# Attention with batches 1 to 3 prepared inside it, row maxima over pairs of banks, and PV in the middle of a round

### Which function is being tuned?

```python
x = x + attn(_layernorm(x, axis=-1), ln_w, ln_b, wq, wk, wv, wo)      # x: (4, 1024, 128) float32
x = x + moe(_layernorm(x, axis=-1), rw, rb, w1, b1, w2, b2, ...)      # 8 experts, unchanged here

def attn(x, w, b, wq, wk, wv, wo):                                     # 16 heads of 8
    y = layernorm(x) * w + b
    q, k, v = (einsum('bsd,hde->bhse', y, m) for m in (wq, wk, wv))
    scores = einsum('bhse,bhte->bhst', q, k) / sqrt(8) + causal        # -inf above the diagonal
    weights = softmax(scores, axis=-1)
    out = einsum('bhst,bhte->bshe', weights, v).reshape(4, 1024, 128) @ wo
    return out + x
```

### What was edited?

Only batch 0 is prepared ahead of attention. Six half-batches (batches 1 to 3) are prepared during the first two groups of each of the first three batches: GpSimd normalises and splits, TensorE transposes and multiplies, ScalarE copies. Row scores come in units of two heads in two neighbouring banks, which one maximum of VectorE reads; the causal mask is added by TensorE, with one more 128-column product for each diagonal piece. Row pairs, the turned maxima, the turned outputs and the preparation share two places of two banks each (a ring); column scores keep three banks and PV has one. The prologue is 24 + 15 pairs. The maxima are turned by one transpose, not eight. PV of a round is issued after its second column score. All loops over groups are unrolled.

```diff
+def row_units(tiles):
+
+    wide = [(qt, False, hs) for qt in range(tiles // 2, tiles) for hs in range(2)]
+    last = [(qt, True, hs) for hs in range(2) for qt in sorted(range(tiles), key=lambda t: -(t % 4))]
+    out = []
+    while wide or last:
+        out += last[:1] + wide[:1] + last[1:2]
+        wide, last = wide[1:], last[2:]
+    return out
...
+def attention_plan(rounds, units, groups, HG, G):
+
+
+    NR, NU = len(rounds), len(units)
+
+    def rows(j, u0, u1):
+        return [("row", j, u) for u in range(u0, u1)] if j < groups else []
+
+    ring = rows(0, 0, NU) + rows(1, 0, FIRST_TURN) + [("turn", 0)] + rows(1, FIRST_TURN, LEAD)
+    slots = {None: range(len(ring))}
+    ends = [max(k for k, r in enumerate(rounds) if r[0] == qh) for qh in range(2)]
+    sizes = {"yt": 500, "q": 700, "k": 700, "v": 400, "out": 1000, "turn": 0}
+
+    def cost_of(x):
+        return 2 * unit_width(units[x[2]]) + 150 if x[0] == "row" else sizes[x[0]]
+
+    for i in range(groups):
+        work = rows(i + 1, LEAD, NU) + rows(i + 2, 0, BEFORE_TURN)
+        work += [("turn", i + 1)] * (i + 1 < groups) + rows(i + 2, BEFORE_TURN, LEAD)
+        e = prepared_in(i, G)
+        if e is not None and e < 2 * (groups // G - 1):
+            for at, kind in ((4, "yt"), (7, "q"), (9, "k"), (11, "v")):
+                work.insert(at, (kind, e))
+        full = sum(cost_of(("row", 0, u)) for u in range(NU)) + sum(cost_of(x) for x in work if x[0] != "row") + 2 * sizes["out"]
+        cost = []
+        for k in range(NR):
+            for h in range(HG):
+                cost.append(rounds[(k + AHEAD) % NR][3] + 150 + (2 * rounds[k][3] if h == 0 else 0))
+        whole, spent, done, at = sum(cost), 0, 0, 0
+        for k in range(NR):
+            for h in range(HG):
+                begin = len(ring)
+                if i > 0 and (k, h) == (1, 2):
+                    ring.append(("out", i - 1, 1))
+                    done += sizes["out"]
+                if (k, h) == (ends[0] + 2, 0):
+                    ring.append(("out", i, 0))
+                    done += sizes["out"]
+                spent += cost[HG * k + h]
+                while at < len(work) and (done + cost_of(work[at]) / 2) * whole <= spent * full:
+                    ring.append(work[at])
+                    done += cost_of(work[at])
+                    at += 1
+                if (k, h) == (NR - 1, HG - 1):
+                    ring += work[at:]
+                slots[i, k, h] = range(begin, len(ring))
+    slots["end"] = range(len(ring), len(ring) + 1)
+    ring.append(("out", groups - 1, 1))
+    return ring, slots
...
+                def normalise(e):
+
+                    b, u = e // 2 + 1, e % 2
+                    if e > 0:
+                        wait_apart(pool, s_yt, e, s_passed_pool)
+                    for t in range(CH):
+                        at = u * CH + t
+                        last = pool.tensor_scalar(y[:, t], tokens[:, b, at], scale[:, 1, b, at:at + 1], offset[:, 1, b, at:at + 1],
+                                                  ALU.mult, ALU.add)
+                    last.then_inc(s_y, 1)
+                    for t in range(CH):
+                        at = u * CH + t
+                        last = pool.tensor_scalar(tokens[:, b, at], tokens[:, b, at], scale1[:, b, at:at + 1],
+                                                  offset[:, 0, b, at:at + 1], ALU.mult, ALU.add)
+                    last.then_inc(s_scaled, 1)
...
+                def row_piece(buf, j, u):
+
+                    g = j % G
+                    qt, last, hs = units[u]
+                    n = unit_width(units[u])
+                    k0 = (qt + 1) * P - n if last else 0
+                    for x in range(2):
+                        h, bank = 2 * hs + x, psum[:, 2 * buf + x]
+                        if last:
+                            pe.matmul(bank[:, n - P:n], identb[:], triangle[:], start=True, stop=False, skip_group_check=True)
+                        piece = pe.matmul(bank[:, 0:n], QS[0:STACK, g, h, qt * P:(qt + 1) * P],
+                                          KS[0:STACK, g, h, k0:k0 + n], start=not last, stop=True, skip_group_check=True)
+                    piece.then_inc(s_rows, 1)
+
+                def turn_maxima(buf, j):
+                    pe.wait_ge(s_negm, j + 1)
+                    pe.transpose(psum[0:MROWS, 2 * buf].bitcast(BF16)[:, 0:P], negm[:, j % 2].rearrange("p c h t -> p (c h t)"),
+                                 identb[:]).then_inc(s_mturn, 1)
...
+                def prepare_piece(buf, kind, e):
+
+                    bank = psum[:, 2 * buf]
+                    if kind == "yt":
+                        pe.wait_ge(s_y, e + 1)
+                        for t in range(CH):
+                            last = pe.transpose(bank[:, t * P:(t + 1) * P], y[:, t], ident[:])
+                        last.then_inc(s_yt, 1)
+                    elif kind == "v":
+                        for t in range(CH):
+                            last = pe.matmul(bank[:, t * P:(t + 1) * P], yT[:, t * P:(t + 1) * P], wv_s[:], start=True, stop=True)
+                        last.then_inc(s_v, 1)
+                    else:
+                        pe.wait_ge(s_yT, e + 1)
+                        pe.matmul(bank, (wq_s if kind == "q" else wk_s)[:], yT[:], start=True, stop=True).then_inc(s_prod, 1)
...
+                def fill(n):
+
+                    x = ring[n]
+                    if n >= 2:
+                        before = ring[n - 2]
+                        if before[0] == "row":
+                            pe.wait_ge(s_max, before[1] * NU + before[2] + 1)
+                        elif before[0] == "turn":
+                            pe.wait_ge(s_mrow, before[1] + 1)
+                        elif before[0] == "out":
+                            pe.wait_ge(s_norm, 2 * before[1] + before[2] + 1)
+                        elif before[0] == "yt":
+                            pe.wait_ge(s_yT, before[1] + 1)
+                        elif before[0] == "v":
+                            pe.wait_ge(s_vw, before[1] + 1)
+                        else:
+                            pe.wait_ge(s_part1, 2 * before[1] + (before[0] == "k") + 1)
+                    if x[0] == "row":
+                        if x[2] == 0:
+                            pe.wait_ge(s_ld[x[1] % G], 16 * NLD * (x[1] // G + 1))
+                        row_piece(n % 2, *x[1:])
+                    elif x[0] == "turn":
+                        turn_maxima(n % 2, x[1])
+                    elif x[0] == "out":
+                        turn_out(n % 2, *x[1:])
+                    else:
+                        prepare_piece(n % 2, *x)
...
+                for i in range(GROUPS):
                     for k in range(NR):
+                        j, r = divmod(i * NR + k + AHEAD, NR)
                         for h in range(HG):
+                            if j < GROUPS:
+                                col(j, r, h)
+                            if h == 1:
+                                values(i, k)
+                            for n in slots[i, k, h]:
+                                fill(n)
...
+                def evac(i, qh):
+                    act.wait_ge(s_pv, i * NR + ends[qh] + 1)
+                    act.activation(osum[:, qh], outs, ACT.Copy).then_inc(s_oevac, 1)
...
+                def maxima(buf, j, u):
+
+                    qt, last, hs = units[u]
+                    n = unit_width(units[u])
+                    c = cand[:, j % 2, qt, 2 * hs:2 * hs + 2, 0 if last else 1]
+                    pair = psum[:, 2 * buf:2 * buf + 2, 0:n]
+                    dve.wait_ge(s_rows, j * NU + u + 1)
+                    dve.reduce_max(c, pair, AX.X).then_inc(s_max, 1)
+
+                def join(j):
+
+                    dve.wait_ge(s_max, (j + 1) * NU)
+                    dve.tensor_reduce(negmax[:, j % 2].rearrange("p h t -> p t h"), cand[:, j % 2], AX.X, ALU.max,
+                                      negate=True).then_inc(s_whole, 1)
```

More of the change, by code:

```diff
@@ L42, in attention_plan @@
             rounds.append((qh, kt, q0, (qh + 1) * half - q0))
[L44 to L85, removed]
-    return out
+    return rounds
@@ L110, in build @@
     assert D == P and H * HD == P and S % 512 == 0
[L112 to L120, removed]
+    rounds = attention_rounds(S)
+    units = row_units(T)
+    ring, slots = attention_plan(rounds, units, B * G, HG, G)
+    NR, NU = len(rounds), len(units)
     diag = [r for r, (qh, kt, q0, n) in enumerate(rounds) if kt * P == q0]
@@ L270, in prepare @@
         rest = sb("rest", [P, 2, 2, W])
+        mask = sb("mask", [P, P])
         s_x = [sem(f"s_x{b}") for b in range(B)]
@@ new lines, in _ @@
+                x_0 = tokens[:, 0]
+                for u in range(2):
+                    pool.wait_ge(s_y[u], 1)
+                wait_apart(pool, s_scale1, 1, s_passed_pool)
```

(220 more changed lines are left out.)

611 lines of the change are left out of this document (220 added, 391 removed).

### What did one profiled run look like?

The page is one execution under the profiler, slowest core; times in us unless marked ns, Lnnn a source line. Parts: engine busy times, 40 slices in busy tenths (PEclk is TensorE's granted clock), DMA queues, the critical chain, the costliest instruction groups (busy, mean ns, idle before and its releaser), DMA issues. The chain is left out here.

```text
span 822.5 us, 16398 instructions
## 1 busy us (share of the span) xinstructions
PE 690.5 (84%) x4324; PEld 317.9 (39%) x4324; DVE 549.6 (67%) x1766; ACT 460.6 (56%) x1002; POOL 223.7 (27%) x329
## 2 busy tenths in 40 slices
PE   0744397999999989999979999999987879968984
PEld 0522022333333333333323333333323856845763
DVE  3998397888888868888868888888600758211222
ACT  1454003777777747767757777767875545334430
POOL 8557000122121121121121221221222001761454
PEclk9966555999999989999999999999998859997997
DMA  6233522010210110211210101100081500433530
GB/s 112 78 142 132 177 85 85 24 52 26 68 52 27 67 59 18 72 36 38 72 41 36 61 23 61 63 11 2 2 210 35 124 1 19 155 134 123 148 105 22
DMA packets 65323, 57.50 MB, mean 70 GB/s; under 512 B 31569, under 2 KB 58962, under 8 KB 62928
## 3 DMA queue, kind: packets, MB, share of 16 engines
q1 hardware_dynamic: 54080, 48.08, 19.1%
q0 software_dynamic: 2560, 6.03, 2.0%
q10 hardware_dynamic: 8592, 2.30, 1.3%
HBM read 34.65 MB, written 21.64 MB: 68 GB/s over the span
## 5 line engine op out<-in xcount | busy, mean ns | idle before, releaser
L818 ACT ACTIVATE probs<-psum 128x512 f32<-128x512 f32 (+3 forms) x768 | 323.5, 499 | 148.1 <-PE psum L728 144.8
L707 PE MATMUL psum<-KS,QS 72*128 72x512 bf16 (+3 forms) x768 | 245.6, 350 | 36.2 <-PEq L293 22.2
L872 DVE CUSTOM_DVE_ANT_0 psum<-psum,causal 128x128 f32<-128x128 f32 (+3 forms) x512 | 246.2, 504 | 39.5 <-PE psum L707 38.3
L728 PE MATMUL psum<-QS,KS 128*128 128x512 bf16 (+3 forms) x768 | 235.3, 334 | 9.4 <-ACT probs L818 5.2
L876 DVE TENSOR_REDUCE firstmax<-psum 128x1 f32<-128x512 f32 x256 | 176.0, 687 | 52.6 <-PE psum L707 52.1
L743 PE MATMUL psum<-probs,VS 128*32 128x512 f32 (+3 forms) x1536 | 166.8, 506 | 8.1 <-issue 7.4
L685 POOL TENSOR_SCALAR_AFFINE_SELECT probs<-probs 128x512 f32<-128x512 f32 x128 | 81.2, 634 | 320.5 <-ACT probs L818 320.5
L728 PEld LDWEIGHTS psum<-QS,KS 128*128 128x128 bf16 x768 | 73.1, 98 | 190.6 <-ACT probs L818 135.9
L707 PEld LDWEIGHTS psum<-KS,QS 72*128 72x128 bf16 x768 | 74.7, 99 | 132.4 <-DVE rowmax L872 43.2
L872 DVE DVE_READ_ACCUMULATOR2_ANT rowmax<- 128x1 f32 x512 | 72.1, 141 | 0.6
L1237 POOL DMA_INDIRECT sorted_rows<-rowbuf,slot x32 | 31.5, 985 | 69.3 <-DVE slot L1460 59.9
(11 more groups left out here) (160 smaller groups left out, 612.2 us busy)
## 6 DMA issues: line engine op xcount, KB each, us to landing
QS<-q_parts SPq DMA_DIRECT2D x48, 192.0 KB
KS<-k_parts SPq DMA_DIRECT2D x48, 192.0 KB
sorted_rows<-empty SPq DMA_DIRECT2D x1, 4112.0 KB, 17.9
w_s<-in_L_ffn_w_dram SPq DMA_DIRECT2D x16, 256.0 KB, 4.4
VS<-v_columns SPq DMA_DIRECT2D x16, 236.0 KB
q_parts<-parts SPq DMA_DIRECT2D x8, 384.0 KB, 2.6
k_parts<-parts SPq DMA_DIRECT2D x8, 384.0 KB, 3.3
v_columns<-vwin SPq DMA_DIRECT2D x8, 334.0 KB, 3.7
```

Source lines behind the costliest of these rows:

```text
L707: pe.matmul(rows[buf][:, 0:w], QS[0:STACK, g, h, qt * P:(qt + 1) * P], KS[0:STACK, g, h, c * 512:c * 512 + w], start=True, stop=True).then ...
L728: pe.matmul(cols[c % COLS][:, 0:n], KS[:, g, h, kt * P:(kt + 1) * P], QS[:, g, h, q0:q0 + n], start=True, stop=True).then_inc(s_cols, 1)
L818: act.activation(probs[:, r % 4, h, 0:n], cols[(r * HG + h) % COLS][:, 0:n], ACT.Exp).then_inc(s_exp, 1)
L872: dve.tensor_tensor_reduce(tile, tile, causal[:, 512 - n:], 1.0, MASKED, ALU.add, ALU.max, rowmax[:, w, qt, h:h + 1]).then_inc(s_max, 1)
```

### What were the times without the change?

| | |
|---|---|
| profiled execution | 824.7 us, span 822.5 us |
| TensorE (PE) busy, whole span | 690.5 us (84%) |
| VectorE (DVE) busy | 549.6 us (67%) |
| ScalarE (ACT) busy | 460.6 us (56%) |
| GpSimd (POOL) busy | 223.7 us (27%) |
| 100 to 580 us | PE 455.17, DVE 399.86, ACT 314.56, POOL 91.55 of 480 us; granted clock 0.94 |
| weight loads of the column scores | idle before them 190.6 us, of which 135.9 until ScalarE's exponentials |
| weight loads of the row scores | idle before them 132.4 us, most until VectorE's maxima |

### What was expected?

TensorE and VectorE were taken to share the bound. From 824 us, 42 gained in front and 12 added (25 of 75 us new TensorE work, less some 13) gave 794 us, range 752 to 840.

### Faster or slower?

The changed kernel takes 982.4 us (median of four runs, 969.3 to 989.4) where the kernel before took 824.45 us in the same comparison: 1.18 times as long (95% interval 1.172 to 1.188). The ratio is taken from the two faster runs, 969.3 and 976.5 us, because the two at 988.3 and 989.4 us count as slow runs, at a mean granted clock of 0.83 beside 0.85 and 0.84. The profiled execution has a span of 974.7 us against 822.5.

The account below looks back on a forecast made before the run.

Parts of the forecast that it names:

- The path of the sum: Whole kernel: 824 us, less 42 in front, plus 12 in the column stage, where a third of 75 us TensorE work lands.
- The start: Ahead of the first column score: three batches' preparation moved away saves 40 us, prologue pairs a few more; 42 us gained.
- The preparation: Column stage: six half-batches cost TensorE some 4.1 us each, 25 us in all, with a third of new work landing.
- The mask products: Column stage: 32 a group on TensorE at 0.126 us each, less seven transposes saved; about 50 us in all.
- 13 us back by shorter waits and loop ends: Column stage: pair maxima and PV's middle place shorten TensorE's weight-load waits and loop ends go; some 13 us back.
- The other side, 857 us: Column stage: two ring places let no wait be filled, so TensorE takes all 75 us; 857 us, slower given 0.18.

### Why was the prediction wrong?

The forecast was 794 us (752 to 840) and faster, the kernel took 982.4 us. The main cause is one that the forecast had no term for: **in the changed kernel a group's keys, queries and values are loaded two groups ahead instead of three, so the load begins in the very group whose row scores need it.** It runs about 20 us (issued at 244.94, ready at 264.64), the row scores stand 9 us after its start, and TensorE stops up to 10.3 us in 13 groups, 89.2 us in all; after such a stop its granted clock was 0.52 for 6.4 us. With the loads put back three groups ahead (at a batch's first group behind its stores) and nothing else changed, the kernel took 882.0 us, 100 us less by the medians and 82 us between the nearest runs. With only the loads of the kernel before made two groups ahead, that one went from 823.9 to 967.9 us. Both ways the load's place carries the larger part of the 158 us.

- *The path of the sum: the step that failed.* The forecast added busy times of TensorE and asked how much of them would be hidden; it put waits for loads at nothing, without saying so. The new order of the load queue (two groups ahead, and behind the stores at a batch's first group) was in the change, but was never held against the load's own duration. In the kernel before the same load is issued a group ahead of the one that first reads it, and costs nothing.
- *Preparing inside attention makes the load late by itself.* A batch's last half is prepared and stored in the group in which, three groups ahead, its first group should be loaded. With the loads early for all other groups, three stops of 22.1 us in all were left, and around one of them two groups took 42 and 39 us instead of 32. With that wait taken away as well, the kernel took 849.8 us: a further 32 us less.
- *The start: 42 us forecast, 38.1 measured.* The mechanism was right. The first row score came 36.9 us earlier (58.9 against 95.9 us, 40 had been reckoned), but the prologue behind it shrank by 1.1 us only (37.5 against 38.6), not by a few: in both kernels it runs at a granted clock of 0.50.
- *The preparation: 25 us reckoned and a third of it allowed; 23 measured by the medians* (849.8 us with it, 826.7 without, both with all loads early) and 29 by the two profiled executions (844.7 and 815.6). All of it was on the path, and it was priced too low: at the full clock a group with a half-batch took 37.45 us where a plain one took 32.0, so 5.4 us each where 4.1 had been reckoned.
- *The mask products: 50 us reckoned at 0.126 us each (less the transposes saved), 15 measured* (a plain group took 32.0 us with them and 31.07 without, 0.03 us each). The row that priced them, eight transposes in 1.01 us, was read in the prologue, where the granted clock was 0.50. In a group of the kernel before, at 1.00, the same eight took 0.61 us, 0.076 us each:

```profile
156.74 0.61 PE L715 MATMUL psum<-identb,negm 128*12 128x128 bf16 x8
```

  At that price 32 products are 2.4 us a group (an estimate), still more than the 0.93 us that a group lost by them. Leaving them out of the changed kernel gave 986.8 us in one run, no gain.
- *13 us back by shorter waits and loop ends.* Not shown. VectorE's busy time did fall (549.6 to 474.0 us), but a plain group at the full clock takes 32.0 us without preparation or late loads, where one of the kernel before took 30.4 to 30.7:

```profile
189.00 1.96 SPq L622 DMA_DIRECT2D QS<-mrow  x3
219.37 1.96 SPq L622 DMA_DIRECT2D QS<-mrow  x3
250.05 1.94 SPq L622 DMA_DIRECT2D QS<-mrow  x3
```

  A new stop of 1.4 us came with the single transpose of the maxima, which waits for GpSimd's split: 24.8 us in 16 stops where nothing was prepared. The forecast has no term for it. Without it and the mask products some 29.7 us a group would be left (32.0 less 1.4 and 0.93, an estimate), so the 13 us may stand behind it; no run took the stop away.
- *The other side, 857 us.* The forecast's way to a slower kernel was a TensorE with no idle time in which the new work could be hidden. TensorE was the reverse of that: it was busy 84% of the span before and 77% after. The slower outcome came from a transfer.

The steps from 982.4 down, by the medians: 100 us the loads, 32 us the wait behind the stores, 23 us the preparation; what is left, 826.7 us, is 1.0045 times the kernel before (1.0015 to 1.0074), though it leaves out the preparation of three batches. What PV's place, the pairs and the stop at the turned maxima did one by one was not measured.

The Trainium skill's page "DMA: Bandwidth & Descriptors", under "Rules for kernel authors", advises to issue a DMA early, compute, and wait on its semaphore late; the run with the loads back three groups ahead agrees, with its 100 us. The Trainium skill's page "TensorE: Matmul & The Clock Gate", under "HAM oscillation — how this bites in real kernels", describes a kernel whose TensorE waits for a transfer in every tile and so begins each tile at the lower clock; the trace agrees, with 0.52 behind a stop of 10.24 us.

### What carries over to other kernels?

When a stage is moved or merged, write down for each transfer when it is issued, how long it runs and when its first reader stands, in the new order. A load that cost nothing before says only that it had slack, and engine busy times say nothing of how much. If the new order needs a store ahead of a load, the data has to be ready earlier by the whole length of store and load.

### What did the runs show of the hardware?

A stop of TensorE costs more than its length, and not by a fixed amount. In the changed kernel the 6 us behind each of the 13 stops for loads ran at a granted clock of 0.50 to 0.72, eleven of them at 0.55 or less, and the stops of 2 us were no better than those of 10: after 2.11 us it was 0.51, after 10.24 us 0.52.

```profile
171.53 0.22 PE L691 MATMUL psum<-triangle,identb 128*128 128x128 bf16 x1 [2.11 <-DMA VS<-v_columns]
```
```profile
171.53:177.50 5.97, 5.97 (x22) 1.90 (x22) 3.70 (x4) 2.17 (x4) 1.19 (x3) 0.51 0.00 0
```

The shorter stops at the turned maxima went either way. Without preparation, a stop of 1.41 us that ended at 329.70 us was followed by 0.57 from 331 to 335, and the same stop of 1.41 us ending at 362.94 by 1.00 from 364 to 368. With the loads three groups ahead, a stop of 1.41 us ending at 370.28 was followed by a long stretch at the lower level though TensorE stayed busy:

```profile
371.00:375.00 4.00, 3.87 (x25) 1.59 (x22) 2.53 (x3) 1.79 (x7) 0.63 (x1) 0.69 0.13 34
375.00:380.00 5.00, 5.00 (x30) 1.54 (x28) 2.15 (x4) 2.45 (x7) 1.27 (x2) 0.50 0.01 2
380.00:385.00 5.00, 5.00 (x25) 1.84 (x22) 2.45 (x2) 2.44 (x5) 0.63 (x1) 0.50 0.02 3
385.00:390.00 5.00, 5.00 (x22) 1.63 (x21) 2.18 (x2) 1.88 (x6) 0.63 (x1) 0.54 0.00 0
```

The changed kernel's times go with its mean granted clock (969.3 us at 0.851, 989.4 at 0.829) and spread further than those of before (823.2 to 825.8), which hides small gains such as the mask products' 15 us. Why the clock returned after one stop and not after the other stays open.
